# Masked maxima on VectorE and fewer mask products on TensorE in the first two attention phases of a four-layer kernel

## The chip, the cores and the metric

The program runs on one core of a Trainium2 chip. The metric is the device time of one launch in microseconds. The profile is one execution of the same program with its trace; PE is TensorE's matrix product, PEld its weight load, DVE is VectorE, ACT ScalarE, POOL GpSimd.

## The reference

Four transformer layers run one after the other on 8 sequences of 512 tokens of width 128. Only the attention of the first two concerns us. Both have 16 heads of width 8.

```python
# layer 0, after RoPE on q and k
scores = jnp.einsum('bhtd,bhkd->bhtk', q, k) / jnp.sqrt(jnp.float32(dh))
rel = k_idx[None, :] - q_idx[:, None]
local_ok = (rel <= 0) & (rel >= -(lw - 1))              # lw = 128
allowed = (local_ok | key_global | query_is_global) & (rel <= 0)   # every 64th token is global
w = jax.nn.softmax(jnp.where(allowed, scores, -1e9), axis=-1)
out = jnp.einsum('bhtk,bhkd->bhtd', w, v)
# layer 1: each query sees itself and the 31 keys before it
p = jax.nn.softmax(jnp.where(mask, sc, -jnp.inf), axis=-1)
out = jnp.einsum('bhnij,bhnjd->bhnid', p, Vw)
```

## The kernel before, in words

The program is a row of phases with a barrier between them. One function, `swapped_phase`, writes two of them: `a0` (layer 0, tiles named a0..., with RoPE and far keys) and `a1` (the local attention of layer 1, tiles named a1...). Every engine has its own written-out list of instructions, in one common order of steps k; semaphores hold the engines together.

A sequence (a "batch" b, 8 of them) has 4 units u, and a unit has 4 heads, one in each block of 32 partitions. A unit takes 8 steps. In a step two things run side by side, each for two of the four heads:

- **s**: the scores of 128 queries against the keys that they can see (256 columns in a0, 160 in a1, 128 at the sequence's start). They serve only to find each query's maximum.
- **t**: ten steps later the turned scores, 128 keys against their queries, with the negative maximum already added to the queries' side (`up`). ScalarE's exp of them are the softmax weights `et`, which the value product then multiplies.

Ahead of the scores PE writes the mask into the PSUM bank: a bf16 product of the identity with a mask tile of zeros and -1e30, one for each of the two s banks (`masks`, L527) and one for each of the two t banks (L532). The scores are then accumulated onto it (`scores`, L546 and L556; L550 adds the few far keys in a0). VectorE reduces each s bank to the negative maximum (`maxima`, L684), ScalarE takes exp of each t bank (`weights`, L775), and every second step PE multiplies four `et` tiles by the values (`values`, L572). The s banks are three and rotate, bank 0 to 2; so are the t banks, 3 to 5. A bank is written again when its reader has counted up `s_taken` or `t_taken`: the first s bank of step k needs the second maximum of step k-2, the second needs the first maximum of step k-1.

Once in a unit PE turns the maxima (L630) and VectorE adds them to the queries (`add_bias`, L690). Once in a batch come the other pieces (`extras`): projections of q, k and v (L646, L643), their copies on VectorE, the gathering of sums and denominators (L622), four reciprocals (L735), and in a0 the attention of the global queries. POOL makes masked copies of q, k and v, four or five instructions in a unit.

Of the kernel before, what the change touches and what calls it, by code (L numbers as in the profile page):

```python
# [16 lines left out]
P = 128  # L17
D = 128
NB = 8
T = 512  # L20
NT = T // P
HP = 4
H = 16
# [126 lines left out]
def build(nc, xT_in, w_in, i_in, c_in, m_in, out):  # L150
    ctx = ExitStack()
    with ctx:
# [265 lines left out]
        def swapped_phase(tag, oT, proj, s_mask, t_mask, prev, rope=False, far=False):  # L418

            NU, LAG = NB * HP, 2  # L420
# [3 lines left out]
            LAST_VALUES = 8 + LAG + 2 + 6  # L424
            K_END = 8 * NU + 8 + LAG + 13
# [8 lines left out]
            def values_step(k):  # L434
                k -= 8 + LAG + 2
                return (k // 8, k % 8 // 2) if k % 2 == 0 and 0 <= k < 8 * NU else None
# [25 lines left out]
            for k in range(K_END):  # L462
# [6 lines left out]
             sums_out, cleared) = sems(tag, "s_full s_taken t_full t_taken a_ready b_ready v_ready av_step qk_ready "  # L469
                                       "ones_set inverted top_found exp_done own_ready gsum_ready gq_ready sums_out cleared")  # L470
            with ExitStack() as c:
# [7 lines left out]
                et = [pair(f"et{h}_", T) for h in range(HP)]  # L479
# [3 lines left out]
                if far:  # L483
# [3 lines left out]
                    ga, gden, gown, gpick = (sb(tag + n, [P, w], F32, c) for n, w in (("ga", H * (DH + 1)), ("gden", 1), ("gown", P), ("gpick", 8)))  # L487
                zero = sb(tag + "zero", [1, T], BF16, c)
# [18 lines left out]
                with nc.Block() as block:  # L507
                    @block.tensor
                    def _(pe):
# [24 lines left out]
                        def scores(k):  # L534
# [7 lines left out]
                            for n in range(2):  # L542
                                if s:
                                    u, q, _ = s
                                    h, w = heads_of(s)[n], s_cols[q]
                                    mm = pe.matmul(s_ps[S_AT["s", k, n] % 3][:, 0:w], a[u % 2][rows(h), q * P:(q + 1) * P],  # L546
                                                   kT[u // HP % 2][rows(h), (q + 1) * P - w:(q + 1) * P], start=False, stop=True,
# [1783 lines left out]
```

## Time and profile before

| | us |
|---|---|
| median of 3 runs | 4982.15 |
| the profiled execution | 4976.34 |
| its span | 4974.6 |
| the stretch of phase a0, 28 to 598 | 570 |
| the stretch of phase a1, 925 to 1335 | 410 |

The span is what the trace covers; the execution's own time is 1.7 us longer. The two phases that the change touches are 980 us of the span; everything after them waits for them at a barrier. In TensorE's rows an fp32 product stands as two records, a bf16 product as one.

### The profile page before, as it was taken

Reading aid. Unit: us, or ns where it says so; the run is one execution under the profiler, and the core shown is the slowest. Engines: PE = TensorE matmul, PEld = TensorE weight load, DVE = VectorE, ACT = ScalarE, POOL = GpSimd, SP = SyncE. Lnnn points to the kernel's source line nnn. Section 1 sums busy time; section 2 is a strip of 40 time slices with the busy share of each in tenths; the row PEclk is TensorE's granted clock in tenths of the full one; section 3 lists DMA queues with packets and bytes.
Section 4 is the critical chain, followed back from the end, with each engine's and each line's share of the span. In section 5 each row is a group of like instructions: output and inputs, shape, how many; then the busy total and the mean of one; then the engine's idle time right before and its main releaser. Section 6 shows DMA issues by size and latency. Waiting matters only on the chain. (4 is left out here: it accounts for less than half of the span.)

```text
span 4974.6 us, 68429 instructions
## 1 busy us (share of the span) xinstructions
PE 4118.0 (83%) x21680; PEld 2242.1 (45%) x21680; DVE 3415.3 (69%) x9801; ACT 2015.4 (41%) x4275; POOL 1669.6 (34%) x1642
## 2 busy tenths in 40 slices
PE   7999866899897768788788788764799969998799
PEld 4555422355463346566566566542233323332344
DVE  3555443455433489999999999975588968898312
ACT  2333322233323334444444444432466635664333
POOL 2222100122100034444444444420577747775000
PEclk9999966799856868787777777765799989999799
DMA  2000000000000000000000000000122212221000
GB/s 83 2 2 2 2 0 0 1 2 2 2 0 0 5 1 1 1 1 1 1 1 1 1 1 1 1 1 0 55 65 64 69 47 65 68 68 47 0 6 11
DMA packets 42624, 84.35 MB, mean 17 GB/s; under 512 B 4561, under 2 KB 8657, under 8 KB 42065
## 3 DMA queue, kind: packets, MB, share of 16 engines
q1 hardware_dynamic: 42032, 73.81, 4.6%
q10 hardware_dynamic: 288, 6.73, 0.3%
q8 instruction: 162, 2.65, 0.2%
q14 instruction: 142, 1.16, 0.1%
HBM read 77.90 MB, written 2.62 MB: 16 GB/s over the span
## 5 line engine op out<-in xcount | busy, mean ns | idle before, releaser
L993 PE MATMUL bank<-a2kT,a2qx 128*128 128x32 f32 (+37 forms) x1024 | 518.5, 660 | 280.5 <-ACT a2ex L1143 280.5
L1120 DVE MATCH_REPLACE8 a2rest<-a2top,a2rest 128x40 f32<-128x40 f32 (+49 forms) x1440 | 600.9, 428 | 0.0
L1264 POOL TENSOR_TENSOR a2ex<-a2ex,a2rest 128x512 f32<-128x512 f32 (+5 forms) x264 | 321.9, 1247 | 813.8 <-ACT a2rest L1154 813.8
L1116 DVE MAX8 a2top<-a2rest 128x8 f32<-128x40 f32 (+49 forms) x1440 | 520.8, 427 | 0.0
L1017 PE MATMUL bank<-a2v,a2et 128*128 128x129 f32 (+10 forms) x2560 | 419.1, 298 | 23.9 <-ACT a2et L1165 23.9
L993 PEld LDWEIGHTS bank<-a2kT,a2qx 128*128 128x128 f32 x1024 | 248.3, 300 | 414.6 <-issue 346.8
L1165 ACT ACTIVATE a2et<-bank 128x512 f32<-128x512 f32 (+2 forms) x344 | 187.1, 566 | 537.9 <-PE bank L1010 537.9
L1017 PEld LDWEIGHTS bank<-a2v,a2et 128*128 128x128 f32 (+10 forms) x2560 | 338.2, 193 | 100.0 <-ACT a2et L1165 46.2
L684 DVE TENSOR_REDUCE a0nmax<-bank 128x1 f32<-128x256 f32 (+3 forms) x512 | 181.0, 389 | 240.3 <-PE bank L546 144.3
L1952 POOL TENSOR_TENSOR mbbu<-mbdtu,mbbs 128x1024 f32<-128x1024 f32 x128 | 299.5, 2355 | 131.3 <-DVE mbhs L1988 107.3
L1952 POOL TENSOR_TENSOR mfbu<-mfdtu,mfbs 128x1024 f32<-128x1024 f32 x128 | 299.3, 2352 | 129.1 <-DVE mfhs L1988 105.6
L1988 DVE TENSOR_TENSOR_SCAN mfhs<-bank,mfbu 128x512 f32<-128x512 f32 x256 | 298.4, 1207 | 34.2 <-POOL mfbu L1952 34.2
L1988 DVE TENSOR_TENSOR_SCAN mbhs<-bank,mbbu 128x512 f32<-128x512 f32 x256 | 298.4, 1207 | 32.0 <-POOL mbbu L1952 32.0
L775 ACT ACTIVATE a0et<-bank 128x256 f32<-128x256 f32 (+1 forms) x512 | 155.0, 354 | 331.9 <-PE bank L556 331.9
L684 DVE TENSOR_REDUCE a1nmax<-bank 128x1 f32<-128x160 f32 (+1 forms) x512 | 136.9, 309 | 163.5 <-PE bank L546 162.3
L2058 ACT ACTIVATE bank<-mbdt,mbneg_a 128x512 f32<-128x512 f32 x256 | 172.7, 687 | 188.1 <-DVE mbhs L1988 186.7
L1853 PE MATMUL bank<-mfhc,cst 128*128 128x512 f32 x512 | 248.2, 607 | 0.7 <-DVE mfhc L1997 0.7
L1853 PE MATMUL bank<-mbhc,cst 128*128 128x512 f32 x512 | 247.8, 606 | 0.7 <-DVE mbhc L1997 0.7
L1143 ACT ACTIVATE a2ex<-bank,a2nmax 128x512 f32<-128x512 f32 (+56 forms) x512 | 197.4, 482 | 120.0 <-DVE a2rest L1106 120.0
L2058 ACT ACTIVATE bank<-mfdt,mfneg_a 128x512 f32<-128x512 f32 x256 | 172.5, 687 | 174.4 <-DVE mfhs L1988 172.9
L527 PE MATMUL bank<-mask,identb 128*128 128x160 bf16 (+4 forms) x1024 | 207.8, 254 | 36.7 <-DVE a0nmax L684 13.4
L775 ACT ACTIVATE a1et<-bank 128x160 f32<-128x160 f32 (+1 forms) x512 | 124.5, 294 | 243.8 <-PE bank L556 242.8
(500 smaller groups left out, 8681.6 us busy)
## 6 DMA issues: line engine op xcount, KB each, us to landing
mfbs<-mfb_rows SPq DMA_DIRECT2D x128, 256.0 KB, 3.1
mbbs<-mbb_rows SPq DMA_DIRECT2D x128, 256.0 KB, 3.2
wts<-w_dram ACTq DMA_DIRECT2D x1, 5995.0 KB, 19.4
xT<-xT_dram SPq DMA_DIRECT2D x1, 2048.0 KB, 25.4
out_dram<-t8xn SPq DMA_DIRECT2D x8, 256.0 KB, 2.3
cst<-consts_dram SPq DMA_DIRECT2D x1, 986.0 KB, 19.2
mask<-masks_dram SPq DMA_DIRECT2D x1, 934.0 KB, 21.0
f_wi<-ints_dram ACTq DMA_DIRECT2D x1, 576.0 KB, 4.7
```

Of the source, the lines that this page charges most:

```text
L527: pe.matmul(s_bank(("s", k, n))[:, 0:w + more], identb[:, :], M(s_mask)[:, P + prev - w:P + prev + more], start=True, stop=False, skip_gro ...
L684: dve.tensor_reduce(nmax[u % 2][:, q, at:at + 1], src[:, 0:s_cols[q] + n_far[q]], AX.X, ALU.max, negate=True).then_inc(s_taken, 1)
L775: act.activation(et[h][j % 2][:, 0:t_cols[j]], src[:, 0:t_cols[j]], ACT.Exp).then_inc(t_taken, 1)
L993: pe.matmul(s_ps[k][:, at:at + w], qx[X % 2][:, n, :, :].rearrange("p h q -> p (h q)"), kT[X // NG % 2][:, 0:w], start=True, stop=False, s ...
L1017: mm = pe.matmul(av[t // 3][:, t % 3 * (P + 1):(t % 3 + 1) * (P + 1)], et[(ch - 1) % 2][0:w, m * P:(m + 1) * P], v[b % 2][0:w, j, :], star ...
L1116: dve.max(top[p][:, r, n, :], tile_of(rest[p], k, at, i)).then_inc(found, 1)
L1120: dve.match_replace(left, top[p][:, r, n, :], left, TAKEN).then_inc(replaced if r < ROUNDS - 1 else taken, 1)
L1264: pool.tensor_tensor(ex[X % 2][:, at], ex[X % 2][:, at], rest[X % 2][:, at], ALU.subtract).then_inc(kept, 1)
L1853: mm = pe.matmul(y_ps[j][:, :], ident, hc[n % 2][:, j, :], start=False, stop=(n == NS - 1), skip_group_check=True)
L1952: pool.tensor_tensor(bu[n % RING][:, :, :], dtu[:, :, :], bs[n % RING][:, :].unsqueeze(1).to_broadcast([P, DI, T]), ALU.mult).then_inc(bu_ ...
L1988: dve.tensor_tensor_scan(run(hs[p][:, j, :]), run(da_ps[2 * p + j][:, :]), run(bu[n % RING][:, j, :]), 0.0, ALU.mult, ALU.add).then_inc(sc ...
L2058: act.activation(da_ps[2 * (n % 2) + j][:, :], dt[e][:, j, :], ACT.Exp, scale=neg_a[:, j * NS + n:j * NS + n + 1]).then_inc(da_ready, 1)
```

## The change

For s, PE no longer writes a mask. The scores go straight into the bank, and VectorE's `tensor_tensor_reduce` reads the bank and the mask tile, writes -(score + mask) to a scratch tile `seen` and the smallest of it, from a start of 3e38, to `nmax`. For t, PE writes the mask only for the first of the step's two heads. The second head's scores go in bare; after ScalarE's exp VectorE takes the smaller of `et` and a tile `keep_at` that is 0 where masked and 3e38 elsewhere (`cut`). The value products wait for `cut_ready`, are issued two steps later than before (CUT = 4 in place of 2), and `et` has three buffers in place of two, each narrower.

```diff
-            NU, LAG = NB * HP, 2
+            NU, LAG, CUT = NB * HP, 2, 4
 ...
             def values_step(k):
-                k -= 8 + LAG + 2
+                k -= 8 + LAG + CUT
 ...
-                et = [pair(f"et{h}_", T) for h in range(HP)]
+                et = [[sb(tag + f"et{h}_{i}", [P, P + prev], F32, c) for i in range(3)] for h in range(HP)]
+                seen = pair("seen", P + prev + 4)
+                keep_at = sb(tag + "keep_at", [P, P + prev], F32, c)
 ...
                         def masks(k):
-                            s, t = s_step(k), t_step(k)
-                            if s:
-                                w, more = s_cols[s[1]], n_far[s[1]]
-                                for n in range(2):
-                                    pe.matmul(s_bank(("s", k, n))[:, 0:w + more], identb[:, :], M(s_mask)[:, P + prev - w:P + prev + more], start=True, stop=False,
-                                              skip_group_check=True)
+                            t = t_step(k)
                             if t:
                                 w = t_cols[t[1]]
-                                for n in range(2):
-                                    pe.matmul(t_bank(("t", k, n))[:, 0:w], identb[:, :], M(t_mask)[:, 0:w], start=True, stop=False, skip_group_check=True)
+                                pe.matmul(t_bank(("t", k, 0))[:, 0:w], identb[:, :], M(t_mask)[:, 0:w], start=True, stop=False, skip_group_check=True)
 ...
-                            pe.wait_ge(t_taken, T_AT["t", k - 1, 1] + 1)
+                            pe.wait_ge(cut_ready, 2 * (NT * u + j) + 2)
 ...
-                                dve.tensor_reduce(nmax[u % 2][:, q, at:at + 1], src[:, 0:s_cols[q] + n_far[q]], AX.X, ALU.max, negate=True).then_inc(s_taken, 1)
+                                w, more = s_cols[q], n_far[q]
+                                if k > 0:
+                                    dve.wait_ge(s_taken, S_AT["s", k - 1, n] + 1)
+                                dve.tensor_tensor_reduce(seen[n][:, 0:w + more], src[:, 0:w + more], M(s_mask)[:, P + prev - w:P + prev + more], -1.0, FLT_MAX,
+                                                         ALU.add, ALU.min, nmax[u % 2][:, q, at:at + 1]).then_inc(s_taken, 1)
+
+                        def cut(k):
+                            u, j, _ = t_step(k)
+                            h = heads_of(t_step(k))[1]
+                            at = et[h][(NT * u + j) % 3][:, 0:t_cols[j]]
+                            dve.wait_ge(t_taken, T_AT["t", k, 1] + 1)
+                            if k == 8 + LAG:
+                                dve.wait_ge(keep_set, 1)
+                            dve.tensor_tensor(at, at, keep_at[:, 0:t_cols[j]], ALU.min).then_inc(cut_ready, 1)
 ...
                             if s_step(k):
                                 maxima(k)
+                            if k > 0 and t_step(k - 1):
+                                cut(k - 1)
 ...
-                                if NT * u + j >= 2:
-                                    act.wait_ge(av_step, NT * u + j - 1)
+                                if NT * u + j >= 3:
+                                    act.wait_ge(av_step, NT * u + j - 2)
```

On PE, one step of phase a0 with value products read before as follows (destination, operands, size of the output; the numbers are those of the buffers):

```order
L527 MATMUL bank2<-mask,identb 128x128
L527 MATMUL bank0<-mask,identb 128x128
L532 MATMUL bank3<-mask,identb 128x256
L532 MATMUL bank4<-mask,identb 128x256
L546 MATMUL bank2<-a0kT1,a0a0 128x128
L556 MATMUL bank3<-a0up1,a0kx1 128x256
L546 MATMUL bank0<-a0kT1,a0a0 128x128
L556 MATMUL bank4<-a0up1,a0kx1 128x256
L572 MATMUL bank7<-a0et0_1,a0vx1 32x256
```

The same step of the changed program, where mask, scores and values stand at L529, L544, L555 and L571:

```order
L529 MATMUL bank3<-mask,identb 128x256
L544 MATMUL bank2<-a0kT1,a0a0 128x128
L555 MATMUL bank3<-a0up1,a0kx1 128x256
L544 MATMUL bank0<-a0kT1,a0a0 128x128
L555 MATMUL bank4<-a0up1,a0kx1 128x256
L571 MATMUL bank7<-a0et0_0,a0vx1 32x256
```

Three of four mask products are gone, the wait for bank 0 now stands ahead of the second score alone, and the values that follow belong to the key tile before.

On VectorE, the place where the maxima of a unit of a0 are added to the queries (`a0up`) read before:

```order
L684 TENSOR_REDUCE a0nmax0<-bank1 128x1
L684 TENSOR_REDUCE a0nmax0<-bank2 128x1
L690 TENSOR_TENSOR a0up1<-bank0,a0a1 128x512
L684 TENSOR_REDUCE a0nmax0<-bank1 128x1
L684 TENSOR_REDUCE a0nmax0<-bank2 128x1
```

and reads now (L686 the masked maximum, L697 the cut, L703 the addition):

```order
L686 ISA a0seen0,a0nmax0<-bank1,mask 128x260
L686 ISA a0nmax0 128x1
L686 ISA a0seen1,a0nmax0<-bank2,mask 128x260
L686 ISA a0nmax0 128x1
L697 TENSOR_TENSOR a0et1_1<-a0et1_1,a0keep_at 128x256
L703 TENSOR_TENSOR a0up1<-bank0,a0a1 128x512
L686 ISA a0seen0,a0nmax0<-bank1,mask 128x260
L686 ISA a0nmax0 128x1
L686 ISA a0seen1,a0nmax0<-bank2,mask 128x260
L686 ISA a0nmax0 128x1
L697 TENSOR_TENSOR a0et3_2<-a0et3_2,a0keep_at 128x128
```

A step has five instructions on VectorE where it had two: each masked maximum is built as two, the second of which writes the one column of `nmax`, and a cut stands behind each pair.

## Rows read from the trace of the kernel before

**Rows 1.** Stretches: length; busy PE, PEld, DVE, ACT, POOL; granted clock; DMA share, GB/s
```profile
28.00:598.00 570.00, 552.81 (x5680) 314.58 (x5681) 276.76 (x661) 197.42 (x608) 128.93 (x192) 0.98 0.01 2
925.00:1335.00 410.00, 384.76 (x4399) 218.63 (x4400) 197.18 (x599) 143.28 (x545) 114.19 (x132) 0.95 0.01 2
```

**Rows 2.** Tile a0nmax: its instructions (ns; first, last start), who waited (us, times)
```profile
L630 PE MATMUL bank<-cst,a0nmax x128: 272/273/474, 51.3 to 582.6; 128*128 128x128 f32 x128
...
  PEld bank L527: 70.7, 171
```

**Rows 3.** The same of tile a1nmax
```profile
L630 PE MATMUL bank<-cst,a1nmax x128: 272/273/476, 940.2 to 1317.3; 128*128 128x128 f32 x128
...
  PEld bank L527: 57.9, 181
```

**Rows 4.** Groups by line in a0: busy us, mean ns, idle before
```profile
L684 DVE TENSOR_REDUCE a0nmax<-bank 128x1 f32<-128x256 f32 (+3 forms) x512 | 181.0, 389 | 240.3 <-PE bank L546 144.3 <-PE bank L550 95.7
```

**Rows 5.** The same in a1
```profile
L684 DVE TENSOR_REDUCE a1nmax<-bank 128x1 f32<-128x160 f32 (+1 forms) x512 | 136.9, 309 | 163.5 <-PE bank L546 162.3
```

**Rows 6.** Timeline of a0, two steps: start, us, instruction, idle before and its releaser
```profile
124.94 0.76 DVE L684 TENSOR_REDUCE a0nmax<-bank 128x1 f32<-128x258 f32 x2 [1.01 <-PE bank L550]
124.98 0.66 ACT L775 ACTIVATE a0et<-bank 128x256 f32<-128x256 f32 x2 [0.79 <-PE bank L556]
...
127.27 0.39 PE L527 MATMUL bank<-mask,identb 128*128 128x256 bf16 x2
127.50 0.38 PE L532 MATMUL bank<-mask,identb 128*128 128x256 bf16 x2
```

**Rows 7.** Timeline of a1, one step at the full clock
```profile
1207.17 0.31 PE L527 MATMUL bank<-mask,identb 128*128 128x160 bf16 x2
1207.33 0.30 PE L532 MATMUL bank<-mask,identb 128*128 128x160 bf16 x2
1207.56 0.40 PE L546 MATMUL bank<-a1kT,a1a 32*128 32x160 f32 x1
...
1208.13 0.56 DVE L684 TENSOR_REDUCE a1nmax<-bank 128x1 f32<-128x160 f32 x2 [0.72 <-PE bank L546]
...
1208.51 0.23 PE L527 MATMUL bank<-mask,identb 128*128 128x128 bf16 x1 [0.24 <-DVE a1nmax L684]
...
1208.82 0.37 PE L546 MATMUL bank<-a1kT,a1a 32*128 32x128 f32 x1
```

**Rows 8.** Short stretches of a1, columns as in rows 1
```profile
932.00:935.00 3.00, 2.29 (x17) 1.18 (x14) 1.67 (x6) 0.00 (x0) 0.43 (x2) 0.95 0.00 0
944.00:947.00 3.00, 2.69 (x24) 1.25 (x16) 1.11 (x4) 1.00 (x4) 1.75 (x3) 0.50 0.00 0
959.00:962.00 3.00, 3.00 (x14) 1.45 (x14) 1.25 (x3) 0.45 (x2) 2.81 (x3) 0.50 0.02 5
962.00:965.00 3.00, 3.00 (x35) 1.75 (x31) 1.71 (x5) 0.92 (x4) 0.47 (x1) 1.00 0.00 0
1324.00:1328.00 4.00, 3.83 (x27) 2.04 (x26) 0.00 (x0) 1.05 (x5) 0.00 (x0) 0.50 0.00 0
```

**Rows 9.** Timeline of a1 on PE, steps at half the clock
```profile
951.42 0.58 PE L546 MATMUL bank<-a1kT,a1a 32*128 32x128 f32 x1
...
953.55 0.58 PE L546 MATMUL bank<-a1kT,a1a 32*128 32x128 f32 x1
...
955.18 0.63 PE L546 MATMUL bank<-a1kT,a1a 32*128 32x160 f32 x1
...
959.09 2.08 PE L646 MATMUL bank<-xT,wts 128*128 128x512 f32 x2
```

**Rows 10.** Small instructions elsewhere, by line, shape or tile
```profile
L1120 DVE MATCH_VALUE_LOAD a2rest<-a2top,a2rest 128x8 f32 x1440 | 111.5, 77 | 0.0
...
L1508 ACT ACTIVATION_READ_ACCUMULATOR moe_ex<-bank,moe_nmax x32: 193/204/216, 660.4 to 891.4; 128x1 f32 x32
...
L854 POOL TENSOR_TENSOR a1kx<-a1kx,cst 128x512 f32<-128x512 f32 x32 | 33.2, 1038 | 2.5
```

More of the change, by code:

```diff
@@ L22 @@
 HP = 4
+FLT_MAX = 3.0e38
 H = 16
@@ L545, in scores @@
                                     h, w = heads_of(s)[n], s_cols[q]
-                                    mm = pe.matmul(s_ps[S_AT["s", k, n] % 3][:, 0:w], a[u % 2][rows(h), q * P:(q + 1) * P],
-                                                   kT[u // HP % 2][rows(h), (q + 1) * P - w:(q + 1) * P], start=False, stop=True,
+                                    o_ps = s_bank(("s", k, n))
+                                    mm = pe.matmul(o_ps[:, 0:w], a[u % 2][rows(h), q * P:(q + 1) * P],
+                                                   kT[u // HP % 2][rows(h), (q + 1) * P - w:(q + 1) * P], start=True, stop=True,
                                                    skip_group_check=True)
                                     if n_far[q]:
-                                        mm = pe.matmul(s_ps[S_AT["s", k, n] % 3][:, w:w + n_far[q]], a[u % 2][rows(h), q * P:(q + 1) * P],
-                                                       kT[u // HP % 2][rows(h), 0:n_far[q] * 64:64], start=False, stop=True, skip_group_check=True)
+                                        mm = pe.matmul(o_ps[:, w:w + n_far[q]], a[u % 2][rows(h), q * P:(q + 1) * P],
+                                                       kT[u // HP % 2][rows(h), 0:n_far[q] * 64:64], start=True, stop=True, skip_group_check=True)
                                     mm.then_inc(s_full, 1)
@@ L555, in scores @@
                                     h, w = heads_of(t)[n], t_cols[j]
-                                    pe.matmul(t_ps[T_AT["t", k, n] % 3][:, 0:w], kx[u % 2][rows(h), j * P:(j + 1) * P],
-                                              up[u % 2][rows(h), j * P:j * P + w], start=False, stop=True,
+                                    o_ps = t_bank(("t", k, n))
+                                    pe.matmul(o_ps[:, 0:w], kx[u % 2][rows(h), j * P:(j + 1) * P],
+                                              up[u % 2][rows(h), j * P:j * P + w], start=(n == 1), stop=True,
                                               skip_group_check=True).then_inc(t_full, 1)
@@ L569, in values @@
                             pe.wait_ge(v_ready, u + 1)
-                            pe.wait_ge(t_taken, T_AT["t", k - 1, 1] + 1)
+                            pe.wait_ge(cut_ready, 2 * (NT * u + j) + 2)
                             for h in range(HP):
-                                mm = pe.matmul(att[half][rows(h), j * P:j * P + w], vx[u % 2][:, j, h, :], et[h][j % 2][:, 0:w], start=False,
+                                mm = pe.matmul(att[half][rows(h), j * P:j * P + w], vx[u % 2][:, j, h, :], et[h][(NT * u + j) % 3][:, 0:w], start=False,
                                                stop=(u % 2 == 1 and j == NT - 1), skip_group_check=True)
@@ L744, in _ @@
                         dve.memset(zero[:, :], 0.0).then_inc(cleared, 1)
+                        dve.tensor_scalar(keep_at[:, :], M(t_mask), 0.0, FLT_MAX, ALU.is_equal, ALU.mult).then_inc(keep_set, 1)
                         for n in ("q", "qs", "k", "ks"):
@@ L772, in weights @@
                                 src = full(("t", k, n))
-                                if NT * u + j >= 2:
-                                    act.wait_ge(av_step, NT * u + j - 1)
-                                act.activation(et[h][j % 2][:, 0:t_cols[j]], src[:, 0:t_cols[j]], ACT.Exp).then_inc(t_taken, 1)
+                                if NT * u + j >= 3:
+                                    act.wait_ge(av_step, NT * u + j - 2)
+                                act.activation(et[h][(NT * u + j) % 3][:, 0:t_cols[j]], src[:, 0:t_cols[j]], ACT.Exp).then_inc(t_taken, 1)
                         def take_v(b):
```

8 lines of the change are left out of this document (4 added, 4 removed).

## The prediction

> **What bounds the kernel now.** I read first which part of the span the change can reach at all. The busy times of the two stretches [rows 1] show PE busy for 553 of 570 us in a0 and 385 of 410 us in a1, at a granted clock of 0.98 and 0.95, while VectorE is busy for 277 and 197 us. So both phases are paced by PE, and whatever lies after them only starts earlier or later. Next I want the length of one unit: the turned maxima come once in a unit, so their first and last starts over 31 units [rows 2, 3] give (582.6 - 51.3) / 31 = 17.1 us in a0 and 12.2 us in a1. A batch of four units is 68.5 and 48.6 us, and there are eight in each phase.
>
> PE isn't busy on its own account all that time. The same answers show that its weight loads for the s masks stood waiting for a maximum for 70.7 us in a0 and 57.9 us in a1 [rows 2, 3], that is 8.8 and 7.2 us a batch. The timeline shows where [rows 7]: scores go out at 1207.56, the two maxima run from 1208.13, and the second mask of the next step waits until 1208.51, when the first maximum has freed its bank. PE's own work is then about 68.5 - 8.8 = 59.7 us a batch in a0 and 48.6 - 7.2 = 41.4 us in a1.
>
> **What PE loses.** Mask products are issued one behind the other. Two of 256 columns take 127.50 - 127.27 = 0.23 us [rows 6], two of 160 take 0.16 us [rows 7]. Three steps in four have these widths and the fourth has 128, so a mask is 0.10 us on average in a0 and 0.076 us in a1. Three of four go: 0.30 and 0.23 us a step, over the 32 steps of a batch 9.7 and 7.3 us. PE's own work becomes 50.0 and 34.1 us a batch. If PE's work alone counted, the gain would be 8 x (9.7 + 7.3) = 136 us.
>
> **What VectorE gets.** Its other work is its busy time less the maxima: 276.8 - 181.0 = 95.8 us in a0 and 197.2 - 136.9 = 60.3 us in a1 [rows 1, 4, 5], so 12.0 and 7.5 us a batch. The new maximum streams the same columns as the reduction that it replaces, so I cost its main part like that, 0.389 and 0.309 us [rows 4, 5]. It is no single instruction, though: the changed program has a second one behind it that writes the column of `nmax`. No row of VectorE shows its price. From below it is nothing: two reductions back to back take 0.76 us in a0 [rows 6], less than twice 0.389, so the next start overlaps an end and a short instruction might vanish there. From above it is 0.20 us, which ScalarE's read of its accumulator takes [rows 10]. I take 0.08 us from the 0.077 us of the match-value load [rows 10], the nearest row: also VectorE's, also without a stream. It can't be negative, since it comes on top of a whole pass over the bank.
>
> The cut is one pass over `et`, on average 224 columns in a0 and 152 in a1, queued behind other work. Pairs of reductions take 0.76 us at 258 columns and 0.56 us at 160 [rows 6, 7], so one more in a queue is 0.38 and 0.28 us, and at the mean width I take 0.35 and 0.28 us. Alone it would cost 0.39 and 0.31 us, hidden behind idle time nothing.
>
> So a step costs VectorE 2 x (0.389 + 0.08) + 0.35 = 1.29 us in a0 and 2 x (0.309 + 0.08) + 0.28 = 1.06 us in a1; a batch 32 x 1.29 + 12.0 = 53.3 us and 32 x 1.06 + 7.5 = 41.4 us. That is more than PE's 50.0 and 34.1 us. **VectorE becomes the bound** in both phases, barely in a0, clearly in a1.
>
> **What a batch then takes.** The two engines still hand three s banks to and fro: VectorE can't start before the scores, PE can't write the second score before the first maximum of the step before. The new order puts this wait ahead of one score instead of ahead of a mask, the t masks and all scores, which helps; but both engines are now loaded alike, which hurts, since the pieces of once a unit and once a batch (the added maxima, four reciprocals, the copies of q and k) stall VectorE in lumps that idle PE and the reverse. I leave the waits as large as today's, 8.8 and 7.2 us a batch. A batch is then 53.3 + 8.8 = 62.1 us in a0 against 68.5, and 41.4 + 7.2 = 48.6 us in a1 against 48.6. The gain is 8 x 6.4 = 51 us in a0 and nothing in a1.
>
> **Edits costed at nothing.** The tile `keep_at` is made once while PE projects. The cut of step k-1 waits for ScalarE's second exp of that step. Exp and maxima of a step start together, at 124.98 and 124.94, and take 0.66 and 0.76 us [rows 6]; the cut stands behind the maxima of the next step, so the exp has been ready for about a step. Behind a late cut would queue the added maxima and the next two maxima, for which PE waits; the cover is that step, over 1 us. The value products wait for the cut of three steps before and are issued two steps later; the third `et` buffer pays for that, since exp now asks for the products of three key tiles back, issued two steps earlier. The end of each phase gets two more steps without scores, under 2 us together. VectorE's wait for its own maximum of a step before is long fulfilled when it is reached.
>
> **Rivals.** *The clock falls in a1.* The rows show that the same steps, with four masks and four scores, ran at 0.50 of the clock at 944 to 947 with PE busy for 2.69 of 3 us, and that 1.00 came back only behind the projections that began at 959.09 [rows 8, 9]. Before that it had fallen at the phase's start, when PE ran s steps alone, PE busy for 2.29 of 3 us; and it fell again at the end, where only t steps were left [rows 8]. A changed step, one mask and four scores, puts less through PE than the steps that kept the full clock, and more than those which lost it. At half the clock steps took 2.13 and 1.63 us, 1.88 us on average, against 1208.82 - 1207.56 = 1.26 us at the full one [rows 7, 9]: 1.49 times. If all of a1 ran so, PE's own 34.1 us would be 50.8, a batch 58.0 us, 75 us more than now in the phase. With a quarter of a0 at half clock as well (50.0 x 1.49 + 8.8 = 83.3 us a batch there, 67.4 us on average) a0 keeps 9 us of its gain, and the time is 4982 + 75 - 9 = 5048 us. It makes the change a loss from the point at which 51 / 75, two thirds, of a1 run at 1.2 GHz. For it speaks that a1 has the narrower products and PE would wait for VectorE in every step; against it that a0 and a1 held the full clock through all their ordinary steps.
>
> *The second instruction is free.* VectorE then needs 48.2 and 36.3 us a batch, PE's 50.0 us bound a0, and with today's waits a batch is 58.8 and 43.5 us: 78 + 41 = 119 us gained, 4863 us.
>
> *The second instruction costs what ScalarE's does.* At 0.20 us VectorE's batch is 61.2 and 49.4 us, with the waits 70.0 and 56.6 us: 12 + 64 = 76 us lost, 5058 us. The masked maximum would then not do what it says, replace two instructions by one.
>
> *The cut is held up by POOL.* POOL makes three copies of 1.04 us in a unit (one of them in [rows 10]) from SBUF, and the cut reads two SBUF tiles where the reductions read PSUM. If each copy held up one cut for half its length, that is 1.56 us a unit, over 64 units 100 us on the bound engine: 4982 - 51 + 100 = 5031 us. It turns the gain into a loss from 0.8 us a unit. No row here has the two side by side. The Trainium skill's page "SBUF — State Buffer", section "Who interferes with whom", says that a VectorE instruction with two SBUF inputs contends with a GpSimd instruction that reads SBUF; by that rule the sum would be this 5031 us rather than 4931, and no run here shows it yet.
>
> **How the numbers follow.** My forecast has 0.42: the profiled execution of 4976 us less 51 is 4925 us; the median is 6 us above that execution, so 4982 - 51 = 4931, say 4930 us. The fallen clock has 0.24, the free second instruction 0.16, the dear one 0.10, the held-up cut 0.08. A range from 4855 us (the free instruction, and a little less waiting) to 5055 us (the fallen clock and the held-up cut) leaves out about 2 in 10. Two per cent, 100 us, is about what a measurement of this kernel tells from no change. Faster by more than that needs most of the free case and the best of mine, 0.14; slower by more takes a fallen clock beyond my quarter of a0 or the dear instruction with some waits on top, 0.10; within it lies 0.76.
>
> **What the changed profile would show.** VectorE's busy time near 8 x 53 = 430 us in a0 and 330 us in a1, PE's waits for `nmax` no smaller than now, units of about 15.5 and 12.2 us between turned maxima. A second instruction far from 0.08 us, a cut above 0.4 us, or a granted clock below 0.9 in either stretch would each name the rival that holds. I'm wrong above all if the engines overlap better than today, for then a1 gains too.

## The result, and the profile after

The changed kernel takes 4860.88 us, median of 4 runs (4858.58 to 4863.37), against 4981.64 us of the kernel before beside it: a ratio of 0.9766, 95% interval 0.9746 to 0.9787, about 117 us less where 52 were forecast. One of the four runs of the kernel before took 5900 us; it stands in that median and not in the ratio. The profiled execution has a span of 4857.7 us, 116.9 less than before.

Two measures are used for every kernel here. A phase's length runs from the first clearing of `nmax` to the start of VectorE's last write of the phase. The units are the distances between the turned maxima of one unit and the next, read from the timeline; from the second batch on, the same four come back in every batch at the full clock. They are given in the order in which they follow one another, beginning behind the longest; the fourth, which holds the projections and the reciprocals, is called a batch's last unit here.

| kernel | us (median) | ratio to before (95%) | a0, us | a1, us | clock a0, a1 | units of a batch in a0 | in a1 at full clock |
|---|---|---|---|---|---|---|---|
| before | 4982 | | 576.9 | 413.3 | .98, .95 | 14.7 14.5 17.9 21.9 | 10.7 10.5 12.1 14.9 |
| changed | 4861 | .9766 (.9746-.9787) | 500.8 | 381.3 | .98, .90 | 11.8 11.8 15.1 21.2 | 8.9 8.9 10.5 14.6 |
| read_gone | 4853 | .9746 (.9718-.9773) | 504.9 | 370.6 | .97, .93 | 11.8 11.8 15.1 21.2 | 8.9 8.9 10.5 14.6 |
| vector_more | 4869 | .9788 (.9766-.9810) | 505.0 | 378.5 | .98, .92 | 11.9 11.9 15.3 21.4 | 9.0 9.0 10.6 14.6 |
| exp_narrow | 4850 | .9748 (.9732-.9765) | 501.0 | 373.8 | .98, .92 | 11.8 11.8 15.1 21.2 | 8.9 8.9 10.5 14.6 |
| cut_alone | 4947 | .9946 (.9920-.9971) | 558.3 | 412.8 | .98, .93 | 13.7 13.7 17.0 22.5 | 10.2 10.0 11.7 15.6 |
| wait_ahead | 4997 | 1.0055 (1.0037-1.0073) | 526.7 | 495.4 | .98, .65 | 12.8 12.5 16.1 21.7 | |
| maxima_alone | 4891 | .9836 (.9811-.9860) | 520.1 | 384.0 | .99, .95 | 12.8 12.8 16.2 20.9 | 9.8 9.7 11.1 14.3 |
| masks_later | 6387 | 1.2838 (1.2795-1.2881) | 1391.3 | 1017.5 | .59, .54 | 43.2 43.2 45.0 39.3 | |
| both_cut | 5039 | | 593.1 | 460.8 | .77, .65 | | |
| mask_out | 4894 | .9844 (.9812-.9876) | 486.2 | 435.1 | .96, .68 | 10.9 11.1 14.8 20.5 | |
| pool_short | 4843 | .9735 (.9703-.9768) | 496.9 | 350.8 | .98, .95 | 11.8 11.8 15.2 20.7 | 8.5 8.5 10.1 13.8 |
| copies_two | 4821 | .9688 (.9672-.9705) | 497.8 | 353.2 | .98, .94 | 11.8 11.8 15.2 20.7 | 8.5 8.5 10.1 13.8 |
| copies_act | 4827 | .9696 (.9676-.9716) | 502.0 | 350.8 | .97, .95 | 11.8 11.9 15.2 20.7 | 8.5 8.5 10.1 13.8 |
| copies_fast | 4826 | .9722 (.9697-.9748) | 495.7 | 353.2 | .98, .94 | 11.8 11.8 15.1 20.9 | 8.5 8.5 10.1 14.0 |
| changed_again | 4862 | .9798 (.9772-.9823) | 499.7 | 381.2 | .98, .90 | 11.8 11.8 15.2 21.2 | 8.9 8.9 10.5 14.6 |

(The kernel before took 4969 to 4974 us beside the experiments, so their ratios say more than their times.)

So a0 is 76.1 us shorter, where 51 had been forecast, and a1 32.0, where nothing had. The other 8.8 us lie behind a1, most in the stretch to the gates, which no edit touches: 201.5 us at a granted clock of 0.58 before, 194.0 at 0.61 after. Inside a0, 31 units give 31 x (17.13 - 14.93) = 68 us, the start, where s steps run alone, 5.6 us, the end 2.4; inside a1 the units give 27 us and the start 4.8.

The busy times of the two phases, which answer to [rows 1] (length; busy PE, PEld, DVE, ACT, POOL; granted clock; DMA share, GB/s):

```profile
28.00:530.00 502.00, 494.05 (x4920) 286.72 (x4920) 377.18 (x1436) 202.28 (x609) 137.98 (x192) 0.98 0.01 2
...
849.30:1232.00 382.70, 358.86 (x3632) 209.81 (x3632) 293.14 (x1372) 148.59 (x545) 117.42 (x132) 0.90 0.01 2
```

VectorE is busy for 377 and 293 us, where 430 and 330 were forecast, and a1's clock went from 0.95 to 0.90. Next the tile `a0nmax` and then `a1nmax` (instructions: ns, first and last start; who waited: us, times), for [rows 2, 3]:

```profile
L629 PE MATMUL bank<-cst,a0nmax x128: 272/273/474, 45.9 to 509.1; 128*128 128x128 f32 x128
...
  PEld bank L629: 12.4, 30
  PEld bank L645: 3.7, 14
```

```profile
L629 PE MATMUL bank<-cst,a1nmax x128: 272/273/476, 859.6 to 1209.6; 128*128 128x128 f32 x128
...
  PE bank L544: 7.5, 24
  PEld bank L629: 6.6, 24
```

The 70.7 and 57.9 us for which the weight loads of the s masks had waited for a maximum are gone; no line of PE now waits 13 us for one. What VectorE does in a0 and then in a1, grouped by line (busy us, mean ns, idle before), for [rows 4, 5]:

```profile
L686 DVE CUSTOM_DVE_ANT_0 a0seen<-bank,mask 128x256 f32<-128x256 f32 (+3 forms) x512 | 183.5, 389 | 94.1 <-PE bank L548 48.3 <-PE bank L544 41.1
L697 DVE TENSOR_TENSOR a0et<-a0et,a0keep_at 128x256 f32<-128x256 f32 (+1 forms) x256 | 116.6, 456 | 7.1 <-ACT a0et L791 7.1
L686 DVE DVE_READ_ACCUMULATOR2_ANT a0nmax<- 128x1 f32 x512 | 42.2, 82 | 0.0
...
L686 DVE CUSTOM_DVE_ANT_0 a1seen<-bank,mask 128x160 f32<-128x160 f32 (+1 forms) x512 | 139.2, 307 | 48.4 <-PE bank L544 46.9
L697 DVE TENSOR_TENSOR a1et<-a1et,a1keep_at 128x160 f32<-128x160 f32 (+1 forms) x256 | 119.4, 467 | 7.4 <-ACT a1et L791 7.4
L686 DVE DVE_READ_ACCUMULATOR2_ANT a1nmax<- 128x1 f32 x512 | 41.2, 80 | 0.0
```

The masked maximum takes 389 and 307 ns, as the reduction did, and the read of the accumulator 82 and 80, as costed. But the rows of a0 add up to 342 us beside some 95 of other work, and VectorE is busy for only 377: something overlaps. The timeline of VectorE in a0, for [rows 6], shows what (start, us):

```profile
206.19 0.43 DVE L686 CUSTOM_DVE_ANT_0 a0seen<-bank,mask 128x258 f32<-128x258 f32 x1 [0.57 <-PE bank L548]
...
206.54 0.08 DVE L686 DVE_READ_ACCUMULATOR2_ANT a0nmax<- 128x1 f32 x1
206.54 0.42 DVE L686 CUSTOM_DVE_ANT_0 a0seen<-bank,mask 128x258 f32<-128x258 f32 x1
...
206.89 0.08 DVE L686 DVE_READ_ACCUMULATOR2_ANT a0nmax<- 128x1 f32 x1
206.89 0.42 DVE L697 TENSOR_TENSOR a0et<-a0et,a0keep_at 128x256 f32<-128x256 f32 x1
...
207.23 0.42 DVE L686 CUSTOM_DVE_ANT_0 a0seen<-bank,mask 128x256 f32<-128x256 f32 x1
```

The read and the instruction behind it start at the same moment. Main part, main part and cut follow at 0.35, 0.35 and 0.34 us: the read takes no time of the queue. In all 245 places of each phase where a cut follows a read without an idle gap, it starts within 0.03 us of the read.

The cut costs more in a1 than in a0, though it is narrower. By width in a1:

```profile
L697 DVE TENSOR_TENSOR a1et<-a1et,a1keep_at 128x160 f32<-128x160 f32 x192 | 73.6, 384 | 5.2 <-ACT a1et L791 5.2
L697 DVE TENSOR_TENSOR a1et<-a1et,a1keep_at 128x128 f32<-128x128 f32 x64 | 45.8, 715 | 2.2 <-ACT a1et L791 2.1
```

The longest stand in the batch's last unit, as this timeline of a1, for [rows 7], shows:

```profile
1046.65 1.04 POOL L868 TENSOR_TENSOR a1kx<-a1kT,cst 128x512 f32<-128x512 f32 x1
...
1046.68 1.15 DVE L697 TENSOR_TENSOR a1et<-a1et,a1keep_at 128x128 f32<-128x128 f32 x1
...
1047.76 0.94 DVE L748 RECIPROCAL a1rden<-a1dn 128x128 f32<-128x128 f32 x1
...
1048.62 0.62 DVE L713 COPY a1qT<-bank 128x512 f32<-128x512 f32 x1
...
1049.30 1.34 PE L645 MATMUL bank<-xT,wts 128*128 128x512 f32 x2 [1.52 <-DVE a1qT L713]
```

The cut stands until POOL's copy has ended, then a reciprocal and the copy of q run, and PE has stood still for 1.52 us; in copies_two (below) the cut at this place takes 0.29 us and PE stands for 0.66. The Trainium skill's page "SBUF — State Buffer", section "Who interferes with whom", says that a VectorE instruction with two SBUF inputs contends with a GpSimd instruction that reads SBUF; the trace agrees, 1.15 us here for a cut that takes 0.29 where POOL is idle (copies_act, below).

Two stretches of a1 show the clock, for [rows 8], columns as in the first block:

```profile
1110.00:1120.00 10.00, 9.72 (x126) 6.29 (x125) 9.09 (x47) 5.19 (x21) 4.62 (x5) 1.00 0.01 2
...
1170.00:1180.00 10.00, 10.00 (x87) 5.42 (x85) 6.06 (x31) 3.54 (x13) 3.60 (x4) 0.50 0.01 2
```

Where it fell to 1.2 GHz, a unit of 10.5 us took 13.6 or 15.3, one of 14.6 took 16.2; over a1 that adds up to about 15 us.

### The profile page after: what moved, and what is told of

It reads as the page before. It is cut to its first block and busy times, and to the rows that moved or that the text cites. A ratio compares the mean times of both kernels' runs of the same rounds, so it can differ in the third digit from the quotient of the medians.

```text
span 4857.7 us, 67789 instructions
## 1 busy us (share of the span) xinstructions
PE 4011.3 (83%) x20144; PEld 2192.2 (45%) x20144; DVE 3603.6 (74%) x11339; ACT 2026.1 (42%) x4275; POOL 1682.9 (35%) x1642
## 5 line engine op out<-in xcount | busy, mean ns | idle before, releaser
L1132 DVE MAX8 a2top<-a2rest 128x8 f32<-128x40 f32 (+49 forms) x1440 | 520.1, 425 | 0.0
L686 DVE CUSTOM_DVE_ANT_0 a0seen<-bank,mask 128x256 f32<-128x256 f32 (+3 forms) x512 | 183.5, 389 | 94.1 <-PE bank L548 48.3
L1170 ACT ACTIVATE a2rest<-a2rest,a2nmax 128x512 f32<-128x512 f32 (+14 forms) x480 | 208.1, 513 | 6.3 <-DVE a2rest L1136 6.3
L1122 DVE MATCH_REPLACE8 a2rest<-a2top,bank 128x512 f32<-128x512 f32 (+14 forms) x480 | 203.1, 429 | 0.0
## 6 DMA issues: line engine op xcount, KB each, us to landing
mask<-masks_dram SPq DMA_DIRECT2D x1, 934.0 KB, 21.2
```

Of the source, the lines that this page charges most:

```text
L1132: dve.max(top[p][:, r, n, :], tile_of(rest[p], k, at, i)).then_inc(found, 1)
L1170: e = act.activation(left, left, ACT.Exp, bias=nmax[p][:, n:n + 1])
```

## The experiments

All start from the changed kernel, where nothing else is said.

**read_gone: what does the read of the accumulator cost?**

```diff
-dve.tensor_tensor_reduce(seen[n][...], src[...], M(s_mask)[...], -1.0, FLT_MAX, ALU.add, ALU.min, nmax[...])
+dve.tensor_tensor(seen[n][...], src[...], M(s_mask)[...], ALU.add)
```

> The changed kernel, with the maximum itself left out: the masked scores are still written to `seen` by one instruction over the same columns, but nothing accumulates, `nmax` stays at zero, and the second instruction, the read of the accumulator, is gone. Theory (the next instruction on VectorE starts at the same moment as the read, so the read takes nothing from the queue): the time stays within 10 us of 4861 us, 4851 to 4865 us. Rival (the read takes its 0.08 us from VectorE, 512 times a phase, 41 us a phase): a1, where VectorE is busy for 9.1 of 10 us in ordinary steps, gets shorter by 30 to 41 us, the whole 4815 to 4832 us.

The units are those of the changed kernel to 0.1 us, in both phases, with 1024 reads less. The 10.7 us by which a1 is shorter are clock: its long units add up to 5 us in place of 15. The time came out as the theory had it, but this run alone doesn't show the read to be free: VectorE has room for 0.23 us a step, as the next one shows. That the read takes nothing from the queue stands in the timeline above.

**vector_more: does VectorE bound the phases?**

```diff
+dve.tensor_reduce(spare[k % 2][:, :], C("cos")[:, 0:160], AX.X, ALU.max)   # behind the two maxima of a step
```

> The changed kernel with one more instruction on VectorE behind the two maxima of each step, a maximum over 160 columns of a constant in SBUF whose result nobody uses: by the pairs of maxima 0.24 us, 61 us of VectorE a phase. Theory (a0 is bound by PE and VectorE has 125 idle us there; a1's ordinary steps are bound by VectorE): a0 0 to 20 us longer, a1 35 to 61 us, the whole 4900 to 4940 us. Rival, as predicted (VectorE bounds both phases): about 61 us in each, 4983 us.

The busy times of the two phases, columns as before:

```profile
28.00:534.00 506.00, 496.68 (x4920) 287.89 (x4920) 419.97 (x1692) 201.18 (x609) 133.70 (x192) 0.98 0.01 2
853.50:1233.00 379.50, 355.64 (x3632) 209.21 (x3632) 329.30 (x1628) 148.52 (x545) 116.66 (x132) 0.92 0.01 2
```

VectorE is now loaded as forecast, 420 and 329 us. Yet the 256 more instructions, of 0.31 us each, left a0 4 us longer and a1 2.8 us shorter, with 9 us lost to the clock in place of 15. The theory was right on a0 and wrong on a1. Where the time went in a1, first in the grouped rows, then in what VectorE waited for (us, times, longest):

```profile
L768 DVE TENSOR_REDUCE a1spare<-cst 128x1 f32<-128x160 f32 x256 | 79.8, 312 | 0.0
L698 DVE TENSOR_TENSOR a1et<-a1et,a1keep_at 128x160 f32<-128x160 f32 x192 | 64.4, 336 | 5.5 <-ACT a1et L795 5.5
...
L698 DVE TENSOR_TENSOR a1et<-a1et,a1keep_at 128x128 f32<-128x128 f32 x64 | 34.9, 545 | 2.2 <-ACT a1et L795 2.2
```

```profile
DVE a1seen L687 <- PE bank L545: 21.4, 22, 3.8
```

VectorE's idle time ahead of the maxima fell from 46.9 to 21.4 us, and the cuts, moved against POOL's copies, got 20 us cheaper, 0.08 us a step. The new instruction takes 0.23 us from its start to the next one's. So 9.09 of 10 us busy was no full bound: a net 0.15 us more in each of its eight steps lengthened an ordinary unit of a1 by 0.1 us.

**cut_alone and wait_ahead: which part brings what?** The first is the change without its maxima:

```diff
+for n in range(2): pe.matmul(s_bank(("s", k, n))[...], identb, M(s_mask)[...], start=True, stop=False)   # ahead of the step
-dve.tensor_tensor_reduce(...)
+dve.tensor_reduce(nmax[...], src[...], AX.X, ALU.max, negate=True)
```

> Half of the change: one t mask of two becomes a cut on VectorE and the value products wait two steps longer, but both s masks stay PE products ahead of all scores, with the plain reductions. Theory (PE is the bound, a t mask costs it 1.0 us of an a0 unit and 0.8 us of an a1 unit, by the changed kernel with that mask put back; the cut lies beside PE's work): 32 and 26 us shorter, against 4982 us 4915 to 4935 us. Rival (VectorE's cut makes the maxima late and PE's waits for them eat it): 4970 to 5000 us.

The second is the whole change, but with PE's wait for the step's second s bank where the masks had it:

```diff
 for k in range(K_END):
+    if s_step(k): s_bank(("s", k, 1))
     masks(k)
     scores(k)
```

> The changed kernel with PE's wait for the bank of a step's second s score put back where it stood before, ahead of the step's mask and all its scores. Theory one (PE's waits for the maxima went from 84 and 71 us a phase to under 20 us because the wait now stands ahead of one score): most of them come back, 50 to 70 us in a0 and 40 to 60 us in a1, the whole 4950 to 4990 us. Theory two (the waits went with the mask products and would have gone wherever they stand): 0 to 20 us, 4861 to 4881 us.

In a0, where the clock stayed at 0.98, the kernels make a chain, each one edit from the next: before, cut_alone, wait_ahead, changed. Its lengths are 576.9, 558.3, 526.7 and 500.8 us. So the mask replaced by a cut, with the later value products, gives 18.6 us, the two s masks replaced by the masked maximum 31.6, and the place of the wait 25.9. The time of cut_alone lies between its theory and its rival. In a0 three units got 0.8 to 1.0 us shorter, as the theory had it, but the batch's last one longer (21.9 to 22.5 us). In a1 three units got only 0.4 to 0.5 us shorter, the last went from 14.9 to 15.6 us or more, and the phase stayed as long as before. wait_ahead brought the waits for maxima of a0 back, in the list of who waited for `a0nmax`:

```profile
  PEld bank L529: 84.2, 172
  PE bank L529: 29.7, 69
```

The weight loads' 84 us cost 26 us of time, near the 29.7 us in which PE itself stood, too. So most of a weight load's wait lay beside products that still ran. In a1 the same edit brought the clock down to 0.65 and cost 114 us, which made the kernel 0.6% slower than the one before.

**masks_later: the place alone, with the masks kept.** From the kernel before:

```diff
+pe.matmul(s_bank(("s", k, n))[...], identb, M(s_mask)[...], start=True, stop=False)   # right ahead of score n
 mm = pe.matmul(s_ps[...], a[...], kT[...], start=False, stop=True)
```

> The kernel before with all its mask products and reductions, but the second mask of each pair moved: each s mask stands right ahead of its own score, so PE's wait for the second s bank stands ahead of one mask and one score, and the second t mask stands right ahead of its score. Theory (a good part of the gain is the place of the wait; putting it back cost the changed kernel 26 us in a0): 20 to 32 us shorter in a0 and 20 to 45 us in a1, against 4982 us 4905 to 4942 us. Rival (the place matters only once the products are gone): within 10 us of the kernel before.

It says nothing on the place, since it broke something else (timeline of a0):

```profile
206.17 1.22 PE L543 MATMUL bank<-a0kT,a0a 32*128 32x256 f32 x2
207.31 0.10 PEld L554 LDWEIGHTS bank<-mask,identb 128*128 128x128 bf16 x1 [0.65 <-issue]
207.32 0.39 PE L554 MATMUL bank<-mask,identb 128*128 128x256 bf16 x1
...
207.64 0.50 PEld L555 LDWEIGHTS bank<-a0up,a0kx 32*128 32x128 f32 x2 [0.22 <-issue]
207.64 1.22 PE L555 MATMUL bank<-a0up,a0kx 32*128 32x256 f32 x2
```

Scores take 32 rows of the array. In the changed kernel, as in the one before, nine in ten scores of t start within 0.12 us of one of s; here, with a 128-row mask between them, the mask starts as the score ahead of it ends and the score of t only behind the mask, a median of 0.4 us after the one of s. The clock stays at 1.2 GHz for most of both phases (0.59 and 0.54 granted).

**maxima_alone: the cut undone.**

```diff
-pe.matmul(t_bank(("t", k, 0))[...], identb, M(t_mask)[...], start=True, stop=False)
+for n in range(2): pe.matmul(t_bank(("t", k, n))[...], identb, M(t_mask)[...], start=True, stop=False)
-cut(k - 1)
```

> The changed kernel without the cut: both t masks are products on PE again, the masked maxima and the later value products stay. Theory (a0 is bound by PE, a1 by VectorE, whose cuts POOL holds up): a0 gets longer by one mask of 0.10 us in each of 256 steps, 26 us; a1 loses 119 us of cuts on VectorE and gains 256 x 0.076 = 19 us on PE, and comes out 10 to 35 us shorter; the whole 4850 to 4880 us. Rival (the cut pays in both phases): a0 26 us and a1 19 us longer, about 4906 us.

Three units of four get 1.0 us longer in a0 and 0.6 to 0.9 in a1: about 0.13 and 0.1 us for a t mask on PE, where 0.10 and 0.076 had been costed. The phase a0 is 19.3 us longer, close to what the cut gave in the chain above. a1 at the full clock is worse without the cut by 2.0 us a batch, 16 in the phase and near the rival's 19, but it keeps its clock, so it loses only 2.7 us. The 4891 us lie between the two: a1 did not get shorter as the theory had it, and the rival left out the clock.

**exp_narrow: has PE a new wait, for exp?** PE's weight load of the remaining mask waits for an exp 43.4 us in a0.

```diff
-act.activation(et[...][:, 0:t_cols[j]], src[:, 0:t_cols[j]], ACT.Exp)
+act.activation(et[...][:, 0:32], src[:, 0:32], ACT.Exp)
```

> The changed kernel with ScalarE's exp over 32 columns of each t bank in place of all; the other columns of `et` hold a constant, so most weights are wrong. Theory (PE's waits for an exp to hand back a t bank, 43 us on the mask's weight load in a0 and 19 us in a1, have taken the place of its waits for the maxima): units of a0 get shorter by 0.3 to 1.2 us of 11.8, 10 to 40 us in the phase; a1 5 to 20 us. Rival (those waits are covered by products still running on PE): units stay at 11.8 and 8.9 us within 0.1.

No unit moved, as the rival had it. But the wait itself didn't go away with the shorter exps (who waited for what: us, times, longest):

```profile
PEld bank L529 <- ACT a0et L791: 45.0, 123, 0.4
```

The exps take 0.20 us in place of 0.38, and the load now starts a median of 0.18 us behind the one named, where it had been 0.08. So a shorter exp gives back no time; what ends these 43 us isn't shown.

**both_cut and mask_out: no mask product at all.** In the first, VectorE cuts both tiles; in the second, one stays unmasked.

```diff
-pe.matmul(t_bank(("t", k, 0))[...], identb, M(t_mask)[...], start=True, stop=False)
+for n, h in enumerate(heads_of(t_step(k))): ... dve.tensor_tensor(at, at, keep_at[...], ALU.min)   # both_cut alone
```

> The changed kernel with no mask product left in the steps: VectorE cuts both key tiles, two cuts a step. Theory (PE is the bound of both phases, VectorE has room: 0.24 us more a step cost it 0.1 us a unit): a mask less on PE gives 0.8 to 1.0 us in three units of four, 20 to 24 us a phase in the ordinary steps; the second cut takes some of it back at the batch's last unit, and in a1 a lower clock; the whole 4815 to 4850 us against 4861 us. Rival, as predicted (VectorE is the bound): 0.34 and 0.24 us a step on VectorE, 87 and 61 us, come on top in whole or in part, above 4890 us.

> The changed kernel with the last mask product of a step left out and nothing in its place: the first of the two key tiles of a step stays unmasked, so its weights are wrong; VectorE works as in the changed kernel. Both tiles cut had run at a granted clock of 0.77 in a0 and 0.65 in a1, with VectorE busy for 9.7 of 10 us where the clock was full. Theory (PE with less to do loses its clock by itself): the clock falls below 0.9 in a0 as well, and the time goes above 4861 us, 4880 to 5030 us. Rival (it was the second cut on VectorE, for which PE had to wait): the clock stays near 0.99 in a0, the ordinary units get 0.8 to 1.0 us shorter, the whole 4800 to 4840 us.

both_cut's runs lie between 4980 and 5061 us, too far apart for a ratio, beside 4974 us of the kernel before. The phases of both_cut, then of mask_out:

```profile
28.00:622.00 594.00, 571.53 (x4656) 316.71 (x4664) 461.41 (x1692) 204.60 (x609) 139.24 (x192) 0.77 0.01 1
933.00:1395.00 462.00, 424.17 (x3376) 245.91 (x3376) 362.77 (x1628) 151.70 (x545) 118.37 (x132) 0.65 0.01 1
```

```profile
28.00:516.00 488.00, 471.24 (x4664) 272.07 (x4665) 377.34 (x1436) 201.31 (x609) 139.25 (x192) 0.96 0.01 2
835.50:1272.00 436.50, 406.93 (x3376) 235.99 (x3376) 290.18 (x1372) 150.38 (x545) 117.20 (x132) 0.68 0.01 2
```

In a0 mask_out's rival holds: PE is the bound, and a mask less gives 0.9, 0.7, 0.3 and 0.7 us of the four units at a clock of 0.96. There it was the second cut that brought the clock down. In a1 the theory holds: with the mask gone and VectorE unchanged, the clock falls to 0.68 and the phase grows by 54 us.

**pool_short, copies_two, copies_act, copies_fast: the held-up cuts.** Four ways to have less of POOL beside them:

```diff
-pool.tensor_tensor(kx, kT, C("on4") ..., ALU.mult); pool.tensor_tensor(kx, kx, C("one4") ..., ALU.add)
-pool.tensor_tensor(a, qT, C("hm4") ..., ALU.mult)
+(the same on 32 of 512 columns)                                                           # pool_short
+pool.tensor_scalar(kx, kT, on4, one4, ALU.mult, ALU.add); pool.tensor_scalar(a, qT, hm4, None, ALU.mult)   # copies_two
+act.activation(kx, kT, ACT.Identity, bias=one4, scale=on4); act.activation(a, qT, ACT.Identity, scale=hm4) # copies_act
+(copies_two, with pool.tensor_scalar(a, qT, hm4, 0.0, ALU.mult, ALU.add))                 # copies_fast
```

> The changed kernel with POOL's three copies of a unit cut from 512 to 32 columns; the other columns of `a` and `kx` hold a constant, so the scores are computed of other numbers. Takes POOL's long instructions away from beside the cuts. Theory (the hold-ups lie in VectorE's slack, as PE is the bound): the cuts take 0.28 to 0.43 us everywhere, and both phases stay within 8 us of 501 and 381 us, the whole 4845 to 4865 us. Rival (the held-up cuts cost their excess, 17 us in a0 and 38 us in a1): 4800 to 4825 us.

> The changed kernel with POOL's copies of a unit written as two instructions in place of three: `kx` by one multiply and add with two columns of constants, `a` by a multiply with one. With POOL's copies cut to 32 columns a1 took 350 us in place of 381. Theory one (a cut stands still until the POOL instruction beside it has ended, so the cost goes with POOL's copying time): with two thirds of it a1 gets 5 to 15 us shorter, a0 0 to 2 us, the whole 4845 to 4856 us against 4861 us. Theory two (it is the two SBUF inputs of POOL's instruction that collide; one input and two columns do not): the cuts take 0.28 to 0.43 us and a1 comes down to about 350 us, the whole 4825 to 4840 us.

> The changed kernel with the copies of `a` and `kx` as two instructions of ScalarE a unit, and none of POOL. Theory (the held-up cuts cost a1 about 2 us a batch at the full clock, and by the standing PE the clock as well): the cuts take 0.28 to 0.43 us, a1 350 to 362 us in place of 381, a0 495 to 502, the whole 4825 to 4850 us. Rival (two copies of 0.6 us make the exps late, for which PE waits to get a t bank): ordinary units get longer by 0.3 to 1.0 us, the whole 4865 to 4920 us.

> The changed kernel with POOL's copies as two instructions, each with a multiply and an add: `kx` took 0.76 to 0.83 us so, and `a`, with a multiply alone, 1.56 us. Theory (the shorter POOL's copying, the fewer cuts stand beside it): `a` takes 0.8 us too, the 128-wide cuts in a1 fall from 397 to 300 to 380 ns on average, a1 stays at 350 to 355 us and a0 at 496 to 499 us, the whole 4815 to 4825 us; a gain over the two-instruction version of under 6 us, since its units already run as those with POOL's copies cut to 32 columns.

All four give the same: a1 falls from 381 to 351 to 353 us, a0 hardly moves. Without POOL's copies beside them, in copies_act, the cuts of a1 are (against 384 and 715 ns):

```profile
L697 DVE TENSOR_TENSOR a1et<-a1et,a1keep_at 128x160 f32<-128x160 f32 x192 | 63.0, 329 | 5.4 <-ACT a1et L791 5.4
...
L697 DVE TENSOR_TENSOR a1et<-a1et,a1keep_at 128x128 f32<-128x128 f32 x64 | 18.4, 288 | 2.2 <-ACT a1et L791 2.1
```

Of a1's 30 us the units at the full clock give 0.4, 0.4, 0.4 and 0.8 us, 2.0 a batch and 16 in the phase; the rest is clock, which these kernels keep through all batches of a1 but the first and the last. My theory for pool_short, that the hold-ups lie in VectorE's slack, fell; the rival's 38 us for a1 are near, its 17 for a0 are not. (The whole of pool_short lies above the rival's range because phases that no edit touches took longer, 303 us from a1's end to the last gate in place of 290.) copies_act came out as its theory had it. On copies_two neither theory fits: its cuts still take 397 ns at 128 columns, and yet a1 has the whole gain. An ordinary unit of the changed kernel and the same place of copies_two show why (timelines of a1):

```profile
974.77 1.04 POOL L861 TENSOR_TENSOR a1a<-a1qT,cst 128x512 f32<-128x512 f32 x1 [6.65 <-DVE a1up L703]
...
975.00 0.96 DVE L697 TENSOR_TENSOR a1et<-a1et,a1keep_at 128x128 f32<-128x128 f32 x1
...
975.76 1.09 POOL L868 TENSOR_TENSOR a1kx<-a1kT,cst 128x512 f32<-128x512 f32 x1
...
976.36 0.63 DVE L697 TENSOR_TENSOR a1et<-a1et,a1keep_at 128x128 f32<-128x128 f32 x1
...
976.93 1.04 POOL L870 TENSOR_TENSOR a1kx<-a1kx,cst 128x512 f32<-128x512 f32 x1
...
977.41 0.74 DVE L697 TENSOR_TENSOR a1et<-a1et,a1keep_at 128x160 f32<-128x160 f32 x1
```

```profile
966.63 1.56 POOL L861 TENSOR_SCALAR a1a<-a1qT,cst 128x512 f32<-128x512 f32 x1 [6.68 <-DVE a1up L703]
...
966.83 0.62 DVE L697 TENSOR_TENSOR a1et<-a1et,a1keep_at 128x128 f32<-128x128 f32 x1
```

In the changed kernel one held-up cut follows another. VectorE has no pause there, its maxima come up to 0.7 us later in the unit than in copies_two, and PE's masks 0.4 us later, which is the unit's 0.4 us. In copies_two the one long cut is made up for at the next, of 0.29 us. No product or weight load of PE stands in the list of waits for POOL in the changed kernel's a1, so it isn't that the copies themselves come sooner. All 96 cuts of that a1 that start well inside one of POOL's instructions end 0.15 to 0.18 us behind it; all 49 beside the 1.56 us multiply of copies_two end ahead of it. copies_fast's shorter copies even met more cuts than copies_two's (455 ns at 128 columns, where I had expected under 380), and a1 has the same length.

**changed_again: was a1's lost clock chance?** The changed kernel on the chip of copies_fast.

> The changed kernel once more, beside the version with faster copies. Theory (the held-up cuts make PE stand in a1, and its clock falls there in most executions): 35 to 45 us longer than the faster copies, a1 370 to 385 us at a granted clock of 0.88 to 0.96, its full-clock units 8.9, 8.9, 10.5 and 14.6 us. Rival (the lost clock of a1 was chance): a1 at 0.97 or more, within 25 us of the faster copies.

It was not: a1 takes 381.2 us, and its units are those of the first profile to 0.1 us, the long ones at the same places. It is 36 us slower than copies_fast, as expected. The best of all is copies_two: 4821 us, by the ratios 0.8 to 1.1% below the changed kernel (0.9688 against 0.9766 and 0.9798); the intervals of copies_act and copies_fast overlap its own.

## Why the prediction missed

*PE is the bound before.* It was, and it stayed so: a t mask put back (maxima_alone) costs a0 1.0 us a unit, one taken out (mask_out) gives 0.3 to 0.9, and 0.23 us more a step on VectorE (vector_more) costs it 0.1 to 0.2. In a1 VectorE's held-up cuts have a share as well.

*A mask costs PE 0.10 and 0.076 us.* A t mask was worth about 0.13 and 0.1, an s mask in a0 0.05 to 0.08 (cut_alone against wait_ahead, 16 in a unit). Costed at 2.4 us an a0 unit, three masks gave 1.8 to 2.0 us in three units of a batch (before against wait_ahead) and 0.2 in the last, which also holds VectorE's lump of other work: 50 us in the phase where 78 had been the ceiling.

*The second instruction costs 0.08 us.* This term was wrong. Its duration was right, 82 and 80 ns, but I laid it end to end with its neighbours, though I had seen two reductions start 0.34 us apart that take 0.42. The next instruction starts with the read, so the read costs the queue nothing. The Trainium skill's page "VectorE: DVE Perf Modes", section "Two Vector instructions with no wait between them", counts an accumulator output as two instructions and gives the rule by which an instruction is held until all earlier ones have ended; the trace agrees that those behind the read aren't held.

*VectorE becomes the bound, 53.3 and 41.4 us a batch.* This step failed, and it decided. VectorE is busy for 47.1 and 36.6 us a batch (377 and 293 over eight). And it wouldn't have bound the phases at the forecast load either: vector_more brought it to 52.5 and 41.2 us a batch (420 and 329 over eight), and the phases were still 72 and 35 us shorter than before, where 51 and nothing had been forecast. So for the time it hardly mattered whether the read is free.

*The waits stay as large as today's, 8.8 and 7.2 us a batch, and come on top.* This failed too. In vector_more's a1 a batch takes 43.2 us at the full clock, so no more than 2.0 stand beside VectorE's 41.2. In a0 the sum fits by luck: 52.5 + 8.8 = 61.3 us against 60.5, but there PE is busy for 497 of 506 us and VectorE idle for 86. The engines overlap better than I let them, which the prediction had named as what would prove it wrong above all. In a0 the weight loads' waits for maxima fell from 11 us a batch (70.7 + 12.4 + 2.9 + 2.2 in the list of before, over eight) to 2.3 (12.4 + 3.7 + 1.2 + 0.9 + 0.2), by the place of the wait, as wait_ahead shows. And they had hardly been 8.8 us of time: in wait_ahead 84 us of them cost 26. So PE's own work wasn't 59.7 us a batch before, nor 50.0 after; with the waits gone a batch still takes 59.9 us in a0.

*The cut costs 0.35 and 0.28 us.* In the queue 0.34 and 0.24 to 0.27 where POOL is idle. The rival of the held-up cut was a mechanism of this kernel, though: the cuts take 456 and 467 ns on average, above the 0.4 us that had been named as its sign. It cost a1 30 us, half of it through the clock, and a0 about 5 us at most, instead of 100 us over both.

*The clock.* The rival of the fallen clock came in part: 0.90 in a1, about 15 us, all of a0 untouched. both_cut, mask_out and wait_ahead show how near the rest was: there a1 ran at 0.65 to 0.68 and took 435 to 495 us. Why it falls in just these units of a1 isn't shown; with the copies changed, four times over, it doesn't.

*The rival that held in its premise* was the free second instruction, 4863 us: 58.8 and 43.5 us a batch against 59.9 and 42.9 at the full clock (45.1 with a1's falls). Its sum was right partly by luck: it too kept the waits, took PE's own 50.0 us, and left out the clock; these offset one another, and 8.8 us of the 117 came from behind both phases.

## What to carry to other kernels

Cost an instruction by the distance from its start to the next start in the trace, not by its length: a short one behind a long one may be free. Don't add the waits to the busiest engine's load; load that engine more and see whether the time moves. Don't subtract what a weight load waited from PE's time as I did: in the one place where an edit brought such waits back, 84 us of them were worth 26, and the waits of the products themselves, 30 us, came much nearer. When work is taken from PE, look at the granted clock of each phase first, and when VectorE reads two SBUF tiles, look at what GpSimd's copies beside them make late.

## What the runs showed of the hardware that was not expected

POOL's multiply with a column of constants over 128x512 takes 1.04 us as a tensor by tensor product (L861 of the changed kernel). Written with a scalar column it takes 1.56 us as one operation, and 0.69 us when an addition of zero is put behind it. The rows of copies_two and then of copies_fast:

```profile
L861 POOL TENSOR_SCALAR a1a<-a1qT,cst 128x512 f32<-128x512 f32 x32 | 50.0, 1564 | 172.4 <-DVE a1up L703 151.9 <-PE bank L544 14.6 <-DVE a1nmax L686 5.1
```

```profile
L861 POOL TENSOR_SCALAR a1a<-a1qT,cst 128x512 f32<-128x512 f32 x32 | 22.2, 694 | 174.6 <-DVE a1up L703 151.9 <-PE bank L544 16.8 <-DVE a1nmax L686 5.1
```

And the clock repeats: two executions of the changed kernel, on different occasions, lost it in the same units of a1: among others 13.6 us in place of 10.5 in the second and the fifth of the groups of four.
